# First expert layer computed as tokens by features, with the gates applied to each expert's sum on VectorE

## The chip, the cores and the metric

The kernel runs on the eight cores of one Trainium2 chip. Each core takes 4 of the 32 batches and all the weights; the cores don't talk to each other, and the host only lays out and packs the inputs. The metric is the device time of the slowest core, in microseconds (us).

## The reference

Two layers, each a cross attention and a mixture of experts, both added to x through a tanh gate. B = 32 batches of T = 128 tokens with D = 128 features; the context has 77 tokens a batch.

```
x = x + tanh(g_xattn[0]) * attn16(layernorm(x), ctx)        # 16 heads, rotary, softmax, Wo
x = x + tanh(g_ffn[0])   * moe0(layernorm(x))
x = x + tanh(g_xattn[1]) * attn1(layernorm(x), ctx)         # one head, biases
x = x + tanh(g_ffn[1])   * moe1(layernorm(x))

moe0(u): cont = sigmoid(u @ W_enc + b_enc) @ W_s2c + b_s2c              # 64 features
         probs = softmax(cont @ Wr + br); gate = top 2 of 8, made to sum to 1
         h = relu(cont @ W1[e] + b1[e])                                 # 8 experts, 128 hidden
         out = sum_e gate[e] * (h @ W2[e] + b2[e])                      # 64 features
         layernorm(sigmoid(out @ W_c2s + b_c2s) @ W_dec + b_dec) * ln_g + ln_b
moe1(u): 8 SwiGLU experts of 85 hidden, top 4 by gate, and a shared one; eo = (silu(u @ W1) * (u @ W2)) @ W3
```

## The kernel before

All queues are written out by hand: each engine has one program, and waits on semaphores. A core's 4 batches form two groups of 256 tokens (g = 0, 1). The 16-head attention runs first for all batches (until about 40 us). Then the layers run for group 0 and group 1 in a staggered order:

- **front(g)**: norm of x, encoder, tanh, `c32` (64 features twice, features by tokens) and its split into a high and a low part `cs` (`front_input`, `front_high`, `front_input_low`), the router's logits, and the router's gates on VectorE (`vector_gates`), which TensorE turns (`front_gates`) and ScalarE keeps in `gt0` (`front_keep`).
- **experts of moe0**: for expert n of both groups (n = 0 to 15) TensorE makes `hidden(n)` (two matmuls, hidden features by 256 tokens), ScalarE the `relu(n)`, TensorE spreads the gate over 128 rows by a selection matrix (`spread_gate0(n)`), VectorE multiplies the two (`gated0(n)`), and TensorE adds `W2[e]` times this to `bank_y` (`expert_out(n)`). `expert_bias` adds b2 by the gates.
- **tail(g)**: split of the sum (`tail_high`, `tail_low`), TensorE's spikes, tanh, decode, norm (`d_norm`, its inverse on GpSimd), and the sum into x (`tail_centre`, `tail_add`).
- **a(g)**: the one-head attention: norm, rows, turn, `a_queries`, `a_scores`, `a_shift`, `a_exps`, `a_turn_weights`, `a_attend`, `a_residual`.
- **b(g)**: norm, rows (`b_rows`), turn (`b_turn`), copies (`b_high`), low part (`b_low`), and the second router.
- **the loop**: 24 chunks of 128 hidden units for each group: `up(n)` makes the chunk's two projections with three matmuls each (weights and input split into high and low parts), ScalarE the silu, VectorE the product, and `down(n - 3)` multiplies by w3. The group's other work, and group 1's tail, a and b, stand between the chunks.

The weights of the second layer come in pieces of 128x768 through a ring of eight buffers. `piece_high_(i)` on ScalarE rounds a piece, `piece_low_(i)` on GpSimd makes the rest of it; the semaphore `piece_low` counts them in order. `keep_warm(bank, n)` issues n matmuls on zeros. A norm's inverse is taken by GpSimd (lines 125 and 128), so a norm goes from VectorE to GpSimd and back. Names in the rows: `bank` is any PSUM bank, `gated` and `si` are buffers of the loop that the expert stage uses as well, `l_a_xn`, `l_b_xn` the rows of the norms of a and b, `l_x` the copy of the turned b rows, `l_pt` that of the turned attention weights, `we` is `we2`, `wsl`/`wsh` the parts of W1 and b2.

ScalarE loads a new table of functions ahead of its first silu, by hand at line 885, in the midst of the relus of group 1.

Of the kernel before, what the change touches and what calls it, by code (L numbers as in the profile page):

```python
# [11 lines left out]
NB = 2  # L12
# [304 lines left out]
def build(nc, x_d, ctxt_d, gates_d, wa_d, rows_d, const_d, ws_d, wf_d, wl_d, sel0_d, sel1_d, w1_d, w2_d, w3_d, out_d):  # L317
    with ExitStack() as ctx:
# [23 lines left out]
        sel0 = sb("sel0", [128, E0 * 128], F32R)  # L342
# [14 lines left out]
        def ws_parts(name, i, n=128):  # L357
# [10 lines left out]
        wf_in, wl_in, sel0_in, sel1_in = (signal(f"{n}_in", 16) for n in ("wf", "wl", "sel0", "sel1"))  # L368
# [7 lines left out]
        sel0_zeroed, parts_zeroed, sel1_zeroed, rows_zeroed = (  # L376
            signal("sel0_zeroed"), signal("parts_zeroed", 2), signal("sel1_zeroed"), signal("rows_zeroed", 2))
# [27 lines left out]
        z_made, g_made, r_ready, hp_ready, y_made = (  # L405
            signal(n, E0) for n in ("z_made", "g_made", "r_ready", "hp_ready", "y_made"))
# [46 lines left out]
        r, hp = si, gated[:, 0:3, :]  # L453
# [40 lines left out]
        bank_z, bank_g, bank_y, bank_c = banks[0:2], banks[2:4], banks[4], banks[5]  # L494
# [53 lines left out]
        with nc.Block() as block:  # L548
# [41 lines left out]
            def _(pool):  # L590
# [39 lines left out]
                nc.gpsimd.memset(sel0[:, :].bitcast(F32), 0.0).then_inc(sel0_zeroed.sem, 1)  # L630
                nc.gpsimd.memset(router0.parts[:, :, :], 0.0).then_inc(parts_zeroed.sem, 1)
                nc.gpsimd.memset(router1.parts[:, :, :], 0.0).then_inc(parts_zeroed.sem, 1)
                pool.wait_ge(sel0_zeroed.sem, 1)
                nc.gpsimd.dma_start(sel0[0:2 * E0, :], sel0_d.bitcast(F32R)).then_inc(sel0_in.sem, 16)
# [11 lines left out]
                pool.wait_ge(c_ready.sem, 1)  # L646
                piece_low_(2)
                piece_low_(small)
# [7 lines left out]
                for i in range(small + 1, small + 4):  # L656
                    piece_low_(i)
# [5 lines left out]
                pool.wait_ge(tot_steps.sem, tot_steps.upto(0))  # L663
                piece_low_(small + 4)
# [13 lines left out]
            def _(act):  # L678
# [49 lines left out]
                def relu(n):  # L728
                    act.wait_ge(z_made.sem, n + 1)
                    if n >= 2:  # L730
                        act.wait_ge(hp_ready.sem, n - 1)
                    nc.scalar.activation(r[:, n % 2, :], bank_z[n % 2][:, 0:GT], ACT.Relu, bias=wcol("b1", n % E0, 1))\
                        .then_inc(r_ready.sem, 1)

                def tail_high(g):
                    act.wait_ge(y_made.sem, y_made.upto(g))
# [117 lines left out]
                router0.scalar_exp(nc, act, 0)  # L854
                act.wait_ge(v1_made.sem, 1)
                nc.scalar.copy(v1[:, :], bank_s[1][0:S, :]).then_inc(v1_ready.sem, 1)
                turned(B - 1)
                nc.scalar.mul(gl.rearrange("p a d -> p (a d)"), wf[:, WF["ln_g"][0]:WF["ln_b"][1]], tg[:, 2:3])\
                    .then_inc(gl_ready.sem, 1)
                piece_high_(small)  # L860
                front_keep(0)
                for e in range(E0):
                    relu(e)
                    if e in (3, 5, 7):
                        piece_high_(small + (e - 1) // 2)
                tail_high(0)
                front_turned(1)
                tail_tanh(0)
# [4 lines left out]
                piece_high_(small + 5)  # L873
                router0.scalar_exp(nc, act, 1)
                after_attention0(act)
                a_turned_rows(0)
                a_queries(0)
                relu(E0)
                relu(E0 + 1)
# [3 lines left out]
                relu(E0 + 2)  # L883

                nc.scalar.activation(table[:, :], tg[:, 0:1], ACT.Silu)
                for e in range(3, E0 - 1):
                    relu(E0 + e)
                b_high(0)
                relu(2 * E0 - 1)
# [33 lines left out]
            def _(dve):  # L923
# [242 lines left out]

                def output(b):
# [63 lines left out]
                output_inverse(B - 1)  # L1231
                front_logits(0)
                output_divide(B - 1)
                router0.vector_gates(nc, dve, 0)
                front_input_low(0)
                residual0(B - 1)
                front_norm(1)
                for e in range(E0):
                    gated0(e)
                    if e == 4:  # L1240
                        front_rows(1)
                tail_low(0)
                dve.wait_ge(d_made.sem, 1)
                d_norm.vector_moments(nc, dve, 0)
                for t in range(NB):
                    tail_centre(0, t)
                tail_add(0)
                a_norm_(0)
                front_input_low(1)
# [3 lines left out]
                router0.vector_gates(nc, dve, 1)  # L1253
                a_shift(0)
                gated0(E0)
                a_totals(0)
                gated0(E0 + 1)
                a_residual(0)
                b_norm_(0)
                gated0(E0 + 2)  # L1260
                gated0(E0 + 3)
                b_rows(0)
                for e in range(4, E0 - 1):
                    gated0(E0 + e)
                b_low(0)
                gated0(2 * E0 - 1)
# [63 lines left out]
            def _(pe):  # L1330
# [135 lines left out]
                def spread_gate0(n):  # L1466
                    g, e = divmod(n, E0)
                    if n == 0:
                        pe.wait_ge(sel0_in.sem, 16)
                    if e == 0:  # L1470
                        pe.wait_ge(router0.ready.sem, g + 1)
                    if n >= 2:
                        pe.wait_ge(hp_ready.sem, n - 1)
                    nc.tensor.matmul(bank_g[n % 2][:, 0:GT], sel0[:, e * 128:(e + 1) * 128], gt0[:, g, :], start=True,  # L1474
# [426 lines left out]
```

## Time and profile before

| what | value |
|---|---|
| time, median of 3 runs | 143.04 us (142.95 to 143.07) |
| the profiled execution | 142.92 us |
| its span, core 3 | 141.1 us (cores: 140.6 to 141.1) |
| TensorE busy | 131.0 us |
| VectorE busy | 103.3 us |
| ScalarE busy | 71.8 us |
| GpSimd busy | 54.1 us |

The profile is that of one execution on the slowest core, and counts from the first instruction. A busy time is the union of an engine's instructions; matmuls overlap, so that the durations of single ones add up to more. The operations of VectorE and ScalarE overlap a little too: the next starts some 0.1 us ahead of the end of the one before where it needn't wait for it. In a timeline row "x2" means two instructions in a row, merged, and the brackets give the idle time before the row and what ended it.

### The profile page before, as it was taken

The page shows a single profiled execution, that of the slowest core. Times are in us where ns is not written, and L with a number is a line of the kernel's source. Part 1 is how long each engine was busy: PE and PEld are TensorE (multiplying, and loading weights), DVE is VectorE, ACT ScalarE, POOL GpSimd, SP SyncE. Part 2 cuts the span into 40 slices and gives each one's busy share as a digit, 9 for nine tenths or more (in the row PEclk, how much of TensorE's full clock was granted, in tenths as well). Part 3 has the DMA queues.
Part 4 walks back from the last instruction along what each step waited for, and adds up shares of the span by engine and source line. Part 5 has one row for each costly group of instructions (what it writes and reads, how often), then busy time and mean ns, then how long its engine had stood idle before and what let it go on. Part 6 is the DMA issues. An engine that isn't in the chain of part 4 may idle for free.

```text
span 141.1 us, 3065 instructions; the slowest of 8 cores (140.6 to 141.1 us)
## 1 busy us (share of the span) xinstructions
PE 131.0 (93%) x1013; PEld 112.5 (80%) x1013; DVE 103.3 (73%) x343; ACT 71.8 (51%) x169; POOL 54.1 (38%) x65
## 2 busy tenths in 40 slices
PE   6986999998898999898999999979999999999992
PEld 2464788887674887545798999979999999999992
DVE  0489999988649761594968798699869757766673
ACT  3053799897666695635854754333333333322330
POOL 8406688989261879722660166300200000000000
DMA  4759995123000198000000000000000010000001
GB/s 121 170 108 285 300 292 208 26 88 116 0 0 0 13 359 217 37 0 2 5 0 0 0 0 0 5 2 2 0 5 0 5 37 0 0 7 0 0 0 37
DMA packets 4929, 8.64 MB, mean 61 GB/s; under 512 B 655, under 2 KB 2704, under 8 KB 4896
## 3 DMA queue, kind: packets, MB, share of 16 engines
q1 hardware_dynamic: 4690, 8.10, 19.9%
q0 software_dynamic: 80, 0.29, 0.8%
q8 instruction: 8, 0.13, 0.4%
q14 instruction: 7, 0.06, 0.2%
q10 hardware_dynamic: 144, 0.07, 0.2%
HBM read 8.19 MB, written 0.26 MB: 60 GB/s over the span
## 4 chain that ended last, share of the span: by engine, by line
PE 65%; POOL 13%; issue 9%; DVE 7%; ACT 4%; DVEq 0%; POOLq 0%; ACTq 0%
PE bank L1635 14%; POOL a_p L595 9%; PE bank L305 8%; PE bank L306 8%; PE bank L307 8%; PE bank L1334 5%; PE bank L1490 4%; POOL l_sel L645 2%; PE bank L1345 2%; PE bank L1474 2%; POOL wsl L600 1%; PE bank L1614 1%; PE bank L1515 1%; PE bank L1462 1%; DVE x L1143 1%
## 5 line engine op out<-in xcount | busy, mean ns | idle before, releaser
L795 ACT ACTIVATE si<-bank 128x256 f32<-128x256 f32 x48 | 18.5, 385 | 32.3 <-PE bank L307 32.3
L1635 PE MATMUL bank<-l_w,gated 128*128 128x128 f32 x192 | 28.6, 274 | 0.0
L1116 DVE TENSOR_TENSOR gated<-bank,si 128x256 f32<-128x256 f32 x48 | 20.2, 420 | 7.2 <-ACT si L795 5.9
L1635 PEld LDWEIGHTS bank<-l_w,gated 128*128 128x128 f32 x192 | 25.1, 190 | 0.0
L305 PE MATMUL bank<-xh,w1l 128*128 128x256 f32 x48 | 17.9, 373 | 0.0
L595 POOL TENSOR_TENSOR a_p<-a_p 77x512 f16<-77x512 f32 x13 | 14.8, 1153 | 2.1 <-ACT a_p L686 1.8
L1334 PE MATMUL bank<-idle 128*128 128x512 bf16 x37 | 12.8, 461 | 1.2 <-DVE idle L1173 1.2
L306 PE MATMUL bank<-xl,w1h 128*128 128x256 f32 x48 | 13.6, 282 | 0.0
L307 PE MATMUL bank<-xh,w1h 128*128 128x256 f32 x48 | 13.5, 281 | 0.0
L307 PE MATMUL bank<-xh,w2h 128*128 128x256 f32 x48 | 13.4, 279 | 0.0
L305 PE MATMUL bank<-xh,w2l 128*128 128x256 f32 x48 | 13.4, 278 | 0.0
L306 PE MATMUL bank<-xl,w2h 128*128 128x256 f32 x48 | 13.4, 278 | 0.0
L1345 PE MATMUL bank<-a_kb,a_qz 128*128 128x308 f32 x32 | 11.7, 452 | 1.3 <-DVE a_qz L1164 1.1
L600 POOL TENSOR_TENSOR w1l<-ring,w1h 128x768 fp32r<-128x768 f32 x4 | 7.3, 1830 | 9.7 <-DVE router_parts L289 7.0
L683 ACT ACTIVATE a_p<-bank 77x512 f32<-77x512 f32 x16 | 9.5, 593 | 2.9 <-PE bank L1356 1.9
L1143 DVE SCALAR_TENSOR_TENSOR x<-bank,l_gx,x 128x128 f32<-128x128 f32 x32 | 9.6, 342 | 0.9 <-PE bank L1635 0.5
L1126 DVE TENSOR_TENSOR gated<-bank,gated 128x256 f32<-128x256 f32 x16 | 6.7, 420 | 4.6 <-PE bank L1614 4.5
L1356 PEld LDWEIGHTS bank<-const,a_ss 128*77 128x77 f32 x64 | 7.9, 146 | 2.7 <-DVE a_ss L943 0.4
L1356 PE MATMUL bank<-const,a_ss 128*77 128x128 f32 x64 | 9.6, 273 | 0.3 <-ACT a_p L686 0.3
L686 ACT ACTIVATE a_p<-bank 77x512 f16<-77x512 f32 x16 | 9.4, 586 | 0.0
L306 PEld LDWEIGHTS bank<-xl,w1h 128*128 128x128 f32 x48 | 9.2, 192 | 0.1
L1490 PE MATMUL bank<-gated,we 128*128 128x256 f32 x32 | 9.3, 384 | 0.0
(214 smaller groups left out, 315.1 us busy)
## 6 DMA issues: line engine op xcount, KB each, us to landing
ring<-in_w SPq DMA_DIRECT2D x8, 384.0 KB, 9.5
l_w<-in_w SPq DMA_DIRECT2D x4, 384.0 KB, 6.7
wf<-in_wf SPq DMA_DIRECT2D x1, 526.5 KB, 4.9
ring<-in_ws SPq DMA_DIRECT2D x2, 256.0 KB, 5.9
we<-in_ws SPq DMA_DIRECT2D x1, 512.0 KB, 7.1
a_wa<-in_wa SPq DMA_DIRECT2D x3, 128.0 KB, 4.1
wl<-in_wl SPq DMA_DIRECT2D x1, 265.0 KB, 6.3
x<-in_x SPq DMA_DIRECT2D x1, 256.0 KB, 3.1
```

Of the source, the lines that this page charges most:

```text
L305: nc.tensor.matmul(out, w_low, m_high, start=start, stop=False)
L306: nc.tensor.matmul(out, w_high, m_low, start=False, stop=False)
L307: return nc.tensor.matmul(out, w_high, m_high, start=False, stop=stop)
L595: nc.gpsimd.tensor_tensor(p2[:, u % 4, :], p32[:, u % 2, :], p1[:, u % 4, :], ALU.subtract)\
L795: nc.scalar.activation(si[:, n % 2, :], bank_h1[n % 2][:, 0:GT], ACT.Silu).then_inc(si_ready.sem, 1)
L1116: nc.vector.tensor_tensor(out, bank_h2[n % 2][:, 0:GT], si[:, n % 2, :], ALU.mult)\
L1143: nc.vector.scalar_tensor_tensor(out=x[:, b, :], in0=sum_at(k, t), scalar=tg[:, 3:4] if e is None else gx[:, g, t, e:e + 1], in1=x[:, b, : ...
L1334: nc.tensor.matmul(bank[:, :], idle[:, 0:128], idle[:, :], start=True, stop=True)
L1345: nc.tensor.matmul(bank_s[u % 2][:, 0:NQ * S].rearrange("t (j s) -> t j s", j=NQ), qz[:, c, b * T:(b + 1) * T], kb[:, :, b, :], start=True ...
L1356: last = nc.tensor.transpose(bank_t[u % 2][0:S, j * T:(j + 1) * T], ss[:, u % 3, j, :], ident)
L1490: nc.tensor.matmul(bank_y[:, 0:GT], we2[:, e * 2 * M0:(e + 1) * 2 * M0], hp[:, n % 3, :], start=False, stop=e == E0 - 1).then_inc(y_made.s ...
L1635: made = nc.tensor.matmul(sum_at(k, t), ag[:, n % 4, t * T:(t + 1) * T], w3[:, c * 128:(c + 1) * 128], start=first and (final or t == 0), ...
```

## The change

The experts' second product is turned round. In the kernel before, the gate multiplies the relu (features by tokens), and TensorE sums over the experts in PSUM. In the changed kernel TensorE multiplies the relu, as the stationary operand, by `W2[e]` for each half of 128 tokens, which gives tokens by 64 features in one of three banks, and VectorE multiplies this by the token's gate (a scalar for each partition) and adds it to `acc`. The last expert writes its sum twice side by side (`acc_twice`), and `expert_sum` turns that through the identity into `bank_y`, where b2 by the gates was added before. `spread_gate0`, `gated0`, the selection matrix `sel0`, its memset and its DMA are gone. As the gates are no longer needed for the products, the first relus of a group stand ahead of the router's exponentials on ScalarE. The low parts of pieces 4, 5 and 6 move from GpSimd to VectorE, between `tail_low(0)` and the decoded rows' norm; the order of the other work around the experts is written anew on all four engines.

```diff
 def relu(n):
     act.wait_ge(z_made.sem, n + 1)
-    if n >= 2:
-        act.wait_ge(hp_ready.sem, n - 1)
+    if n >= 3:
+        act.wait_ge(y_made.sem, n - 2)
...
-def gated0(n):
-    dve.wait_ge(r_ready.sem, n + 1)
-    dve.wait_ge(g_made.sem, n + 1)
-    if n >= 3:
-        dve.wait_ge(y_made.sem, n - 2)
-    nc.vector.tensor_tensor(hp[:, n % 3, :], bank_g[n % 2][:, 0:GT], r[:, n % 2, :], ALU.mult)\
-        .then_inc(hp_ready.sem, 1)
+def add_expert(n):
+    g, e = divmod(n, E0)
+    if e == 0:
+        dve.wait_ge(router0.steps.sem, router0.steps.upto(g, 7))
+    dve.wait_ge(y_made.sem, n + 1)
+    for t in range(NB):
+        made, gate = bank_e[n % 3][:, t * M0:(t + 1) * M0], router0.d[:, t, e:e + 1]
+        if e == 0:
+            last = nc.vector.tensor_scalar(acc[:, t, :], made, gate, None, ALU.mult)
+        else:
+            out, so_far = acc[:, t, :], acc[:, t, :]
+            if e == E0 - 1:
+                out = acc_twice[:, g, t, :].rearrange("p (a m) -> p a m", a=2)
...
+            dve.wait_ge(y_summed.sem, y_summed.upto(g, NB * (e - 1) + t + 1))
+            last = nc.vector.scalar_tensor_tensor(out=out, in0=made, scalar=gate, in1=so_far,
+                                                  op0=ALU.mult, op1=ALU.add)
+        last.then_inc(y_summed.sem, 1)
...
+def piece_low_by_vector(i):
+    dve.wait_ge(piece_high.sem, i + 1)
+    dve.wait_ge(piece_low.sem, i)
+    nc.vector.tensor_tensor(piece(low_of, i), came(i), piece(high_of, i).bitcast(F32), ALU.subtract)\
+        .then_inc(piece_low.sem, 1)
...
-def spread_gate0(n):
...
 def expert_out(n):
     g, e = divmod(n, E0)
-    pe.wait_ge(hp_ready.sem, n + 1)
-    nc.tensor.matmul(bank_y[:, 0:GT], we2[:, e * 2 * M0:(e + 1) * 2 * M0], hp[:, n % 3, :], start=False,
-                     stop=e == E0 - 1).then_inc(y_made.sem, 1)
+    if n == 0:
+        pe.wait_ge(we2_in.sem, 16)
+    elif n == 1:
+        pe.wait_ge(router0.logits.sem, 1)
+    elif n == 2:
+        pe.wait_ge(o_sum.sem, B)
+    else:
+        pe.wait_ge(y_summed.sem, NB * (n - 2))
+    pe.wait_ge(r_ready.sem, n + 1)
+    for t in range(NB):
+        last = nc.tensor.matmul(bank_e[n % 3][:, t * M0:(t + 1) * M0], r[:, n % 3, t * T:(t + 1) * T],
+                                we2[:, e * 2 * M0:e * 2 * M0 + M0], start=True, stop=True)
+    last.then_inc(y_made.sem, 1)
+def expert_sum(g):
...
+    pe.wait_ge(y_summed.sem, y_summed.upto(g))
+    for t in range(NB):
+        last = nc.tensor.matmul(bank_y[:, t * T:(t + 1) * T], acc_twice[:, g, t, :], ident, start=False,
+                                stop=t == NB - 1, skip_group_check=True)
+    last.then_inc(sum_turned.sem, 1)
```

VectorE, group 0, in the new order: `front_input_low(0)`, `front_logits(0)`, the gates, `add_expert` 0 to 2, `residual0(3)`, `front_norm(1)`, `add_expert` 3 to 5, `front_rows(1)`, `add_expert` 6 and 7, `tail_low(0)`, the three low parts, `d_norm`, `tail_centre`, `front_input_low(1)`, `tail_add(0)`. GpSimd makes the low part of piece 3 behind the two biases that `front_rows(1)` lets go, and `piece_low_by_vector(4)` waits for it.

On ScalarE, in group 1, from the router's exponentials to the copy of the turned b rows. Before (lines 732 the relus, 144 the copies of turned rows, 761 the queries, 773 the exponentials):

```order
L238 ACTIVATE router_ex<-router_d 128x16
L144 COPY l_a_xt<-bank 128x256
L761 ACTIVATE l_qt<-bank,bqs 128x256
L732 ACTIVATE si<-bank,wf 128x256 x2
L300 CAST gt<-bank 128x256
L773 ACTIVATE l_ex<-l_ss 128x154
L779 COPY l_pt<-bank 77x256
L732 ACTIVATE si<-bank,wf 128x256
L885 ACT_TABLE_LOAD
L885 ACTIVATE table<-tg 128x1
L732 ACTIVATE si<-bank,wf 128x256 x4
L144 COPY l_x<-bank 128x256
```

Now (727 the relus, 756 the queries, 689 a piece's rounding):

```order
L144 COPY l_a_xt<-bank 128x256
L727 ACTIVATE gated<-bank,wf 128x256
L756 ACTIVATE l_qt<-bank,bqs 128x256
L727 ACTIVATE gated<-bank,wf 128x256 x2
L300 CAST gt<-bank 128x256
L768 ACTIVATE l_ex<-l_ss 128x154
L774 COPY l_pt<-bank 77x256
L885 ACT_TABLE_LOAD
L885 ACTIVATE table<-tg 128x1
L689 CAST w2h<-ring 128x768
L727 ACTIVATE gated<-bank,wf 128x256 x3
L144 COPY l_x<-bank 128x256
```

Two relus went ahead of the exponentials, one stands between the copy and the queries, and three are left behind the table load, with a piece's rounding ahead of them.

On TensorE, group 1, from the turn of the attention rows to the scores. Before:

```order
L139 MATMUL bank<-const,l_a_xn 128x128 x2
L1334 MATMUL bank<-idle 128x512
L1527 MATMUL bank<-l_a_xt,wl 128x256
L1334 MATMUL bank<-idle 128x512 x2
L1536 MATMUL bank<-kt,l_qt 128x77 x2
```

Now (1483 and 1484 are `hidden`, 1499 is `expert_out`):

```order
L139 MATMUL bank<-const,l_a_xn 128x128 x2
L1483 MATMUL bank<-cs,wsl 128x256
L1484 MATMUL bank<-cs,wsh 128x256
L1499 MATMUL bank<-we,gated 128x64 x2
L1553 MATMUL bank<-l_a_xt,wl 128x256
L1483 MATMUL bank<-cs,wsl 128x256
L1484 MATMUL bank<-cs,wsh 128x256
L1355 MATMUL bank<-idle 128x512 x2
L1562 MATMUL bank<-kt,l_qt 128x77 x2
```

The product of the group's third expert now stands ahead of the query matmul, and hidden products take the place of idle matmuls.

On VectorE, group 1, from the attention's residual to the low part of the b rows. Before (1001 is `gated0`, 133 the rows, 152 the low part):

```order
L1085 SCALAR_TENSOR_TENSOR x<-bank,tot,x 128x128 x2
L110 BN_STATS b_norm_stats<-x 128x6 x2
L114 BN_AGGR b_norm_mv<-b_norm_stats 128x2 x2
L1001 TENSOR_TENSOR gated<-bank,si 128x256 x2
L133 TENSOR_SCALAR l_b_xn<-x,b_norm_mv,b_norm_work 128x128 x2
L1001 TENSOR_TENSOR gated<-bank,si 128x256 x3
L152 TENSOR_TENSOR xl<-bank,xh 128x256
```

Now (1012 is `add_expert`):

```order
L1097 SCALAR_TENSOR_TENSOR x<-bank,tot,x 128x128 x2
L110 BN_STATS b_norm_stats<-x 128x6 x2
L114 BN_AGGR b_norm_mv<-b_norm_stats 128x2 x2
L1012 SCALAR_TENSOR_TENSOR acc<-bank,router_d,acc 128x64 x4
L1012 SCALAR_TENSOR_TENSOR acc_twice<-bank,router_d,acc 128x128 x2
L133 TENSOR_SCALAR l_b_xn<-x,b_norm_mv,b_norm_work 128x128 x2
L152 TENSOR_TENSOR xl<-bank,xh 128x256
```

All eight experts of the group now stand ahead of the rows; before, two stood between the norm and the rows, and the others behind them.

## Rows read from the trace of the kernel before

**Rows 1.** The page: its first line, and the engines' busy time.

```profile
span 141.1 us, 3065 instructions; the slowest of 8 cores (140.6 to 141.1 us)
...
PE 131.0 (93%) x1013; PEld 112.5 (80%) x1013; DVE 103.3 (73%) x343; ACT 71.8 (51%) x169; POOL 54.1 (38%) x65
```

**Rows 2.** Busy time by stretch, core 3: us, engines' busy (x instructions), clock, DMA.

```profile
62.00:74.00 12.00, 11.08 (x65) 8.26 (x64) 8.68 (x34) 7.42 (x18) 5.27 (x5) 1.00 0.01 2
74.00:108.00 34.00, 33.01 (x278) 32.24 (x276) 28.34 (x109) 14.70 (x39) 7.03 (x9) 1.00 0.01 1
```

**Rows 3.** Timeline from 62 to 75 us: start, us, engine, line, operation, [idle before].

```profile
62.12 0.60 DVE L133 TENSOR_SCALAR l_a_xn<-x,a_norm_mv,a_norm_work 128x128 f32<-128x128 f32 x2
...
63.22 0.37 ACT L144 COPY l_a_xt<-bank 128x256 f32<-128x256 f32 x1 [0.92 <-PE bank L139]
...
64.38 0.47 ACT L761 ACTIVATE l_qt<-bank,bqs 128x256 f32<-128x256 f32 x1 [0.79 <-PE bank L1527]
...
65.61 0.32 DVE L1041 TENSOR_REDUCE top<-bank 128x2 f32<-128x154 f32 x1 [0.93 <-PE bank L1536]
...
67.23 0.37 ACT L779 COPY l_pt<-bank 77x256 f32<-77x256 f32 x1 [0.58 <-PE bank L1550]
...
68.41 0.61 DVE L1085 SCALAR_TENSOR_TENSOR x<-bank,tot,x 128x128 f32<-128x128 f32 x2
...
71.06 0.60 DVE L133 TENSOR_SCALAR l_b_xn<-x,b_norm_mv,b_norm_work 128x128 f32<-128x128 f32 x2 [0.63 <-POOL b_norm_work L128]
...
72.47 0.36 ACT L144 COPY l_x<-bank 128x256 f32<-128x256 f32 x1
...
73.80 0.47 PE L305 MATMUL bank<-xh,w1l 128*128 128x256 f32 x1
```

**Rows 4.** Timeline of ScalarE from 56 to 74 us.

```profile
59.11 0.83 ACT L694 CAST w1h<-ring 128x768 fp32r<-128x768 f32 x1
59.83 0.84 ACT L694 CAST w2h<-ring 128x768 fp32r<-128x768 f32 x1
...
67.99 1.28 ACT L885 ACT_TABLE_LOAD   x1
...
69.40 0.46 ACT L732 ACTIVATE si<-bank,wf 128x256 f32<-128x256 f32 x1
```

**Rows 5.** Timeline of VectorE and GpSimd in three pieces from 38 to 59 us.

```profile
37.55 0.69 DVE L951 TENSOR_TENSOR a_p<-a_p 77x512 f16<-77x512 f32 x1
...
50.84 0.59 DVE L133 TENSOR_SCALAR f_xn<-x,f_norm_mv,f_norm_work 128x128 f32<-128x128 f32 x2
...
52.89 1.81 POOL L600 TENSOR_TENSOR w2l<-ring,w2h 128x768 fp32r<-128x768 f32 x1
...
57.21 0.50 DVE L110 BATCH_NORM_STATS2 d_norm_stats<-bank 128x6 f32<-128x128 f32 x2 [2.59 <-PE bank L1515]
...
57.74 0.25 DVE L114 BATCH_NORM_AGGREGATE d_norm_mv<-d_norm_stats 128x2 f32<-128x6 f32 x2
...
58.33 0.19 POOL L125 TENSOR_SCALAR d_norm_work<-d_norm_mv 128x2 f32<-128x2 f32 x1
```

**Rows 6.** TensorE and ScalarE near 71 us in the timeline; last, the chain's row.

```profile
70.63 0.47 PE L1462 MATMUL bank<-cs,wsl 128*128 128x256 f32 x1
...
71.25 0.47 ACT L732 ACTIVATE si<-bank,wf 128x256 f32<-128x256 f32 x1 [0.57 <-PE bank L1463]
...
72.95 0.55 PE L1567 MATMUL bank<-wl,l_x 128*128 128x8 f32 x4
...
70.55 0.43 PE bank L1490 x2
```

**Rows 7.** Timeline of TensorE from 74 to 77 us, the loop's first two chunks.

```profile
74.69 1.02 PE L1490 MATMUL bank<-gated,we 128*128 128x256 f32 x4
75.37 0.47 PE L305 MATMUL bank<-xh,w1l 128*128 128x256 f32 x1
...
76.64 0.39 PE L1497 MATMUL bank<-ys,wsl 128*128 128x256 f32 x1 [0.22 <-DVE ys L1006]
```

More of the change, by code:

```diff
@@ L655, in _ @@
                 ffn_bias(1)
-                for i in range(small + 1, small + 4):
-                    piece_low_(i)
+                piece_low_(small)
                 d_norm.pool_inverse(nc, pool, 0, exponent)
@@ L872, in _ @@
                 piece_high_(small + 4)
-                piece_high_(small + 5)
+                relu(E0)
+                relu(E0 + 1)
                 router0.scalar_exp(nc, act, 1)
@@ L882, in _ @@
                 a_turned(0)
-                relu(E0 + 2)
                 nc.scalar.activation(table[:, :], tg[:, 0:1], ACT.Silu)
-                for e in range(3, E0 - 1):
+                piece_high_(small + 5)
+                for e in range(5, E0):
                     relu(E0 + e)
                 b_high(0)
-                relu(2 * E0 - 1)
                 for n in range(G * CH):
@@ L1464, in hidden, with expert_out @@
                         .then_inc(z_made.sem, 1)
-                def spread_gate0(n):
+                def expert_out(n):
                     g, e = divmod(n, E0)
                     if n == 0:
[L1469 to L1474, printed above, removed]
-                                     stop=True).then_inc(g_made.sem, 1)
@@ L1478, in expert_bias @@
+                    last.then_inc(y_made.sem, 1)
+                def expert_sum(g):
+                    pe.wait_ge(router0.ready.sem, g + 1)
                     if g == 0:
                         pe.wait_ge(piece_low.sem, small)
-                        pe.wait_ge(we2_in.sem, 16)
-                    if g:
+                    else:
                         pe.wait_ge(ys_ready.sem, g)
                     high, low = ws_parts("b2", 0)
-                    nc.tensor.matmul(bank_y[:, 0:GT], low, gt0[:, g, :], start=True, stop=False)
@@ L1493, in tail_spikes @@
+                    nc.tensor.matmul(bank_y[:, 0:GT], high, gt0[:, g, :], start=False, stop=False, skip_group_check=True)
+                    pe.wait_ge(y_summed.sem, y_summed.upto(g))
+                    for t in range(NB):
+                        last = nc.tensor.matmul(bank_y[:, t * T:(t + 1) * T], acc_twice[:, g, t, :], ident, start=False, stop=t == NB - 1,
+                                                skip_group_check=True)
+                    last.then_inc(sum_turned.sem, 1)
                 def tail_spikes(g):
@@ L1708, in _ @@
                 values()
+                hidden(0)
+                keep_warm(bank_y, 1)
+                hidden(1)
+                keep_warm(bank_y, 1)
+                expert_out(0)
+                hidden(2)
                 out_turn(B - 1)
[L1710 removed]
+                expert_out(1)
+                hidden(3)
                 out_project(B - 1)
[L1712 removed]
+                expert_out(2)
+                hidden(4)
+                keep_warm(bank_y, 1)
                 front_gates(0)
[L1714 to L1724 removed]
+                for e in range(3, E0):
+                    expert_out(e)
+                    if e + 2 < E0:
+                        hidden(e + 2)
                 front_turn(1)
+                expert_sum(0)
                 tail_decode_rows(0)
```

140 lines of the change are left out of this document (64 added, 76 removed).

## The prediction

> **What bounds the kernel now.** I read the page first, then the table by stretches, then the timeline. The page gives 141.1 us of span with TensorE busy for 131.0 of them [rows 1]; the profiled execution took 142.92 us, so 1.8 us lie around the span, and it stands 0.12 us below the median of 143.04. The table by stretches tells what limits each part. From 74 us on TensorE is busy for 33.01 of 34 us, with 278 matmuls recorded, about 0.12 us each: this is the second expert layer, a loop that only TensorE's work sets [rows 2]. From 62 to 74 no engine is full (11.1, 8.7, 7.4 and 5.3 of 12 us), and the timeline shows why: a chain in which each step waits for the one before [rows 3]. In order: attention rows on VectorE at 62.12, their copy on ScalarE at 63.22, scaled queries at 64.38, the scores' maximum at 65.61, the turned weights' copy at 67.23, the residual at 68.41, the last norm's rows at 71.06, the copy at 72.47, the loop's first matmul at 73.80. A reader should see that each start is some 0.04 us behind an end, TensorE's matmuls lying between. So the time is fixed by two sums: when the loop starts, and how much TensorE does from then on.
>
> **The first stage (group 0, 42 to 57 us).** The products run on the first three relus before the gates exist, which takes work forward, but the gates come some 0.5 us later, as their exponentials stand behind two relus on ScalarE. The remaining five relus have two piece copies between them, at 0.72 us each from start to start [rows 4]. I put the sixth expert's sum at 50.7 and with it the rows of the next norm, which now stand behind it. Before they stand at 50.84 [rows 5], so I keep that time; its bounds are 49.8 (GpSimd's inverse) and 51.5. What follows decides: GpSimd adds two biases and then makes one low part, at the place of the row at 52.89, 1.81 us [rows 5], so it ends at 54.6. The three low parts on VectorE wait for this one. Their price has no row; a difference of 512 elements from SBUF takes 0.69 us [rows 5], 256 more at the same pace (0.53 us for 512) give 0.96, so three with their waits take 2.9 us and end at 57.5. The bounds for one are 0.56 (no more than the 512 without its fixed part) and 1.2. Before, the decoded rows' norm starts at 57.21 after 2.59 us in which VectorE had nothing [rows 5]: that gap was the cover, and the three parts overrun it by **+0.3**. Its inverse on GpSimd started at 58.33, 0.34 behind VectorE's end at 57.99 [rows 5], since GpSimd still worked on its own low parts; I count half of that as this wait: **-0.2**. The low part of the second group's input, moved into the wait for this inverse, is covered by it. The attention rows thus start at 62.2. The selection matrix that goes (a memset and a DMA on GpSimd near 12 us) gives nothing: GpSimd then sat idle for ScalarE. The weights of the last layer leave SP's queue after the last residual, a microsecond later than before, and are wanted only at 80 us.
>
> **The queries.** ScalarE now issues a relu behind the copy of the attention rows, and TensorE an expert's product that waits for this relu, ahead of the query matmul. In its queue stand behind that wait the queries, the scores, and all that follows. Before, nothing stood between the copy and the queries. The relu takes 0.47 [rows 6], of which I count 0.4 as ScalarE's operations overlap by some 0.1, and the product 0.43 for its two halves [rows 6]: **+0.8**. The product's price: it now streams 64 columns, two token halves with two passes each, and no row has 64. Four matmuls of 8 columns take 0.55 us from the first start to the last end; less some 0.2 for the last one's own way through they start 0.10 apart. Those of 256 take 0.21 each [rows 6]. The weights they load are as wide as before. I take 0.11 for each, 0.44 together; the bounds are 0.40 and 0.88. The page "TensorE: Matmul & The Clock Gate" of the Trainium skill, section "Back-to-back issue gap", puts an isolated matmul of up to 64 columns at about 60 cycles, 25 ns; by that figure alone a product would be an estimated 0.1 us, and the sum would fall by about 1 us. The row of 8 columns speaks against it: its starts are 0.10 us apart. The three experts' sums ahead of the scores' maximum, on VectorE, take 1.3 us after the gates, which end at 64.7 (0.93 us of idle time ahead of 65.61 [rows 3]). A 128x64 operation from PSUM has no row; a pair of 128x128 takes 0.61 [rows 3], and I take 0.22 for one, between 0.15 and 0.3. They end near 66.1. The maximum itself is wanted 0.9 us later than before, at 66.5, so the idle time covers them. The weights' copy had 0.1 us of TensorE's work in its way, which goes: the copy ends at 67.60 + 0.1 + 0.8 - 0.1 = 68.4.
>
> **The last norm's rows.** This is the largest term. They stand on VectorE behind the sums of experts 5, 6 and 7 of the group, and the relus of these stand on ScalarE behind the table load and now a piece copy too. From the copy's end: 0.02 to the load, 1.41 from its start to the next real instruction (67.99 to 69.40), 0.72 for the piece, 0.47 for relu 5: 2.62 us [rows 4]. Relu 7 can't follow at once, since its hidden product waits for relu 5 and stands behind expert 5's product: 0.05 + 0.44, then 0.62 from a hidden product's first start to its relu (70.63 to 71.25) [rows 6], the relu 0.47, 0.05, expert 7's product 0.44 and its end 0.2, and 0.52 of VectorE for the last sum. That is 2.8 us. The rows start 2.62 + 2.8 = 5.4 us behind the weights' copy. Before they started 71.06 - 67.60 = 3.46 behind it: **+1.9**. The residual and the norm with its inverse, on their own way, 0.8 later than before like the copy, would have them ready at about 71.9, so they wait for the sum, not for GpSimd.
>
> **Down to the loop.** Between these rows and the loop lie 2.74 us before (71.06 to 73.80). In the attention stage the like step, rows to copy, took 1.10 us, here 1.41, as a relu stood in ScalarE's way; and the first load waited 0.2 behind a product on TensorE. Both obstacles are gone: **-0.5**. The turning of the sum fits between the rows' turn and the low part. The loop's start is 73.80 + 0.1 + 0.8 - 0.1 + 1.9 - 0.5 = 76.0. From the loop go two products, 0.68 us (74.69 to 75.37) [rows 7]: **-0.7**. TensorE's wait for the group's spikes in it (the start at 76.64 [rows 7]) shrinks by about **-0.1**: the sum is ready sooner, but ScalarE's copy of it stands behind the first gates.
>
> **Sum**: +0.3 - 0.2 + 0.8 - 0.1 + 1.9 - 0.5 - 0.7 - 0.1 = +1.4 us. 142.92 + 1.4 = 144.3; the median stood 0.12 above the profiled time: **144.4 us**, 1.0% slower. Its own range is 143.7 to 145.2.
>
> **The rivals.**
> *Cheap products and low parts* (0.11). If a 64-column product takes a quarter of the old one, three of them on the path give back 1.0 us; if the low parts take 0.56, another 0.5, after which the decoded rows are the last to come. For it: fewer columns; against it: the 8-column row. It gives 143.4 or, with both, 142.9.
> *The relus hold nothing* (0.11), the other side. ScalarE is busy for 7.4 of 12 us in this stage [rows 2]. If it gets through its relus in its idle gaps, so that the product ahead of the queries is over before the copy is needed, and the last sum ends before the inverse, the terms +0.8 and +1.9 vanish, and the loop starts at 73.4: -1.3 us, 141.7. It decides from the point where relu 5 ends before 69.0, that is, ahead of the table load's end; the queue's order speaks against it.
> *TensorE slows down* (0.12). Every row shows a granted clock of 1.00, the higher of its two levels (2.4 GHz) [rows 2]. Before, the copies of idle matmuls fill TensorE; now it has nearly 2 us without work ahead of relu 5 and is about half empty up to the loop. If the granted clock goes to 1.2 GHz there, 0.12 us a matmul becomes 0.24, and 3 us of the loop at that pace cost 1.5, the products on the chain 0.4: 146.3. The same page of the Trainium skill, Part 1, says that activity releases the throttle, and that idling brings it back; whether this gap is enough no row shows.
> *The terms cancel* (0.05): half of the second hold and cheap products; within 0.2%, 143.0.
>
> **How the numbers follow.** The forecast has 0.61. The range, 142.9 to 146.0, leaves out the second rival and the upper end of the third. Slower by over 0.2% (0.29 us, about what a measurement of this kernel can tell from no change): forecast, clock rival and most of the first, 0.80; within 0.2%: the rest of the first and the fourth, 0.08; faster: 0.12.
>
> **What would show it.** The three low parts in a row on VectorE at about 0.96 each, ending at 57.5; a query matmul 1.5 us behind the copy's start rather than 0.4; the last sum's pair directly ahead of the norm's rows, which start near 73.8, with a wait on TensorE's last product before it and ScalarE's table load and piece copy before that; the loop's first matmul near 76.0. I am wrong if the norm's rows start before 73, if a product takes less than 0.3 us, if the granted clock falls below 1.00, or if the loop's stretch is more than 1 us shorter than before.

## The result, and the profile after

| kernel | time, median | ratio to before, 95% interval | longest span |
|---|---|---|---|
| before | 143.05 us (142.95 to 143.07) | | 141.1 |
| changed | 147.33 us (146.64 to 147.98, 4 runs) | 1.030 [1.026, 1.035] | 144.9 to 146.0 |

The change makes the kernel 3.0% slower: 4.3 us, where 1.4 were forecast. 147.33 lies outside the range, 142.9 to 146.0.

The page of the changed kernel has a row that the page of before lacks, as nothing was to be seen there. PEclk is TensorE's granted clock in tenths, a digit for each 3.6 us:

```profile
span 145.9 us, 3134 instructions; the slowest of 8 cores (143.8 to 146.0 us)
...
PE   6877999997999899779599999997999999999992
...
PEclk9999999999999959999855799999999999999999
```

This is core 1. Core 3, the longest, has the second of the two dips alone. Its table by stretches (us, length, busy time and count of each engine, granted clock, DMA):

```profile
68.00:70.00 2.00, 1.85 (x14) 1.65 (x14) 1.51 (x8) 1.47 (x2) 1.13 (x1) 1.00 0.00 0
70.00:72.00 2.00, 0.37 (x3) 0.40 (x3) 0.99 (x6) 1.84 (x5) 1.48 (x3) 0.93 0.00 0
72.00:74.00 2.00, 2.00 (x10) 1.93 (x11) 0.53 (x3) 0.47 (x1) 0.10 (x1) 0.50 0.04 8
...
80.00:82.00 2.00, 2.00 (x11) 1.94 (x10) 1.80 (x7) 0.53 (x2) 0.00 (x0) 0.51 0.00 0
82.00:84.00 2.00, 2.00 (x21) 2.00 (x19) 0.78 (x5) 1.77 (x4) 0.00 (x0) 1.00 0.00 0
```

TensorE has 0.37 us of work from 70 to 72 us, and from 71.7 us on it runs for 10 us at 0.50, the lower level (1.2 GHz). Before, the clock was 1.00 there [rows 2]. What made the empty stretch stands in the timeline of core 3 (start, us, engine, line, operation, idle time before and what ended it), whose rows answer to [rows 3 to 5]:

```profile
53.10 1.81 POOL L599 TENSOR_TENSOR w1l<-ring,w1h 128x768 fp32r<-128x768 f32 x1
...
55.02 0.96 DVE L1182 TENSOR_TENSOR w2l<-ring,w2h 128x768 fp32r<-128x768 f32 x1 [0.53 <-POOL w1l L599]
...
57.14 0.96 DVE L1182 TENSOR_TENSOR w2l<-ring,w2h 128x768 fp32r<-128x768 f32 x1
...
58.13 0.50 DVE L110 BATCH_NORM_STATS2 d_norm_stats<-bank 128x6 f32<-128x128 f32 x2
...
62.56 0.60 DVE L133 TENSOR_SCALAR l_a_xn<-x,a_norm_mv,a_norm_work 128x128 f32<-128x128 f32 x2 [0.21 <-POOL a_norm_work L128]
...
63.66 0.37 ACT L144 COPY l_a_xt<-bank 128x256 f32<-128x256 f32 x1 [1.06 <-PE bank L139]
...
63.93 0.48 ACT L727 ACTIVATE gated<-bank,wf 128x256 f32<-128x256 f32 x1
...
64.55 0.63 PE L1499 MATMUL bank<-we,gated 128*128 128x64 f32 x4 [0.77 <-ACT gated L727]
...
65.71 0.47 ACT L756 ACTIVATE l_qt<-bank,bqs 128x256 f32<-128x256 f32 x1 [1.30 <-PE bank L1553]
...
68.51 0.37 ACT L774 COPY l_pt<-bank 77x256 f32<-77x256 f32 x1 [0.53 <-PE bank L1576]
...
68.90 1.28 ACT L885 ACT_TABLE_LOAD   x1
...
70.30 0.82 ACT L689 CAST w2h<-ring 128x768 fp32r<-128x768 f32 x1
...
71.02 0.83 ACT L727 ACTIVATE gated<-bank,wf 128x256 f32<-128x256 f32 x2
...
71.39 0.70 POOL L128 TENSOR_TENSOR b_norm_work<-b_norm_work,exponent 128x2 f32<-128x2 f32 x1
...
71.63 1.00 PE L1499 MATMUL bank<-we,gated 128*128 128x64 f32 x4 [1.75 <-ACT gated L727]
...
74.94 0.61 DVE L1012 SCALAR_TENSOR_TENSOR acc_twice<-bank,router_d,acc 128x128 f32<-128x128 f32 x2 [0.52 <-PE bank L1499]
75.47 0.59 DVE L133 TENSOR_SCALAR l_b_xn<-x,b_norm_mv,b_norm_work 128x128 f32<-128x128 f32 x2
...
78.38 0.56 PE L305 MATMUL bank<-xh,w1l 128*128 128x256 f32 x1
...
78.73 0.41 PE L306 MATMUL bank<-xl,w1h 128*128 128x256 f32 x1
...
78.95 0.41 PE L307 MATMUL bank<-xh,w1h 128*128 128x256 f32 x1
```

The forecast order is all there: three low parts of 0.96 us behind GpSimd's one, a relu and a product ahead of the queries, then table load, piece copy, relus, last sum and, with no gap, the norm's rows at 75.47, though GpSimd had the inverse at 72.09. New is what hangs on the same chain: TensorE has nothing for 1.75 us ahead of relu 5's product, and where its clock is 0.50 the loop's matmuls start 0.22 apart (78.73, 78.95) where they were 0.12.

### The profile page after: what moved, and what is told of

Same layout as the page of the kernel before. It is cut to its first block, busy times and chain, and to the rows that moved or that the text cites. A ratio compares the mean times of both kernels' runs of the same rounds, so it can differ in the third digit from the quotient of the medians.

```text
span 145.9 us, 3134 instructions; the slowest of 8 cores (143.8 to 146.0 us)
## 1 busy us (share of the span) xinstructions
PE 133.3 (91%) x1032; PEld 117.4 (80%) x1032; DVE 107.3 (74%) x362; ACT 71.4 (49%) x169; POOL 47.2 (32%) x60
## 4 chain that ended last, share of the span: by engine, by line
PE 66%; POOL 11%; DVE 9%; issue 5%; ACT 5%; DMA 2%; DVEq 0%; ACTq 0%; POOLq 0%
PE bank L1660 13%; POOL a_p L594 8%; PE bank L305 8%; PE bank L306 8%; PE bank L307 8%; PE bank L1499 5%; DMA x<-in_x 2%; PE bank L1355 2%; PE bank L139 2%; PE bank L1366 2%; PE bank L1431 1%; PE bank L1515 1%; PE bank L1483 1%; ACT gated L727 1%; PE bank L1639 1%
## 5 line engine op out<-in xcount | busy, mean ns | idle before, releaser
L1499 PE MATMUL bank<-we,gated 128*128 128x64 f32 x64 | 10.4, 294 | 3.5 <-ACT gated L727 3.2
L1499 PEld LDWEIGHTS bank<-we,gated 128*128 128x128 f32 x64 | 9.4, 210 | 4.7 <-issue 3.9
L1355 PE MATMUL bank<-idle 128*128 128x512 bf16 x32 | 11.2, 452 | 1.2 <-DVE idle L1191 1.2
L305 PEld LDWEIGHTS bank<-xh,w1l 128*128 128x128 f32 x48 | 9.5, 197 | 0.0
```

Source lines behind the costliest of these rows:

```text
L305: nc.tensor.matmul(out, w_low, m_high, start=start, stop=False)
L1355: nc.tensor.matmul(bank[:, :], idle[:, 0:128], idle[:, :], start=True, stop=True)
L1499: last = nc.tensor.matmul(bank_e[n % 3][:, t * M0:(t + 1) * M0], r[:, n % 3, t * T:(t + 1) * T], we2[:, e * 2 * M0:e * 2 * M0 + M0], start ...
```

## The experiments

Each is compared with the kernel before, which ran beside it at 143.03 to 143.06 us (longest span 141.3 in the mean). Theory T1: two costs add up, the order (late first stage, hold at the queries, hold at the last sum) and a clock that falls because the order leaves TensorE without work. T2: the clock's fall belongs to something else, or it costs little. T3, and what else the expectations name, are other bounds for single steps.

**The clock: idle matmuls in the empty stretch.**

```diff
                 hidden(E0 + 6)
+                keep_warm(bank_y, 8)
                 expert_out(E0 + 5)
```

> The changed kernel with eight idle matmuls (0.22 us each, 1.75 us) in the stretch in which TensorE waits for the relu behind the table load; nothing else is touched. Theory one: this empty stretch lets the granted clock fall to 0.50 for some 10 us, which costs about 3 us, and the queues' order costs the rest (about 1.9). Then the clock stays at 1.00, the last norm's rows start near 74.4, the loop near 76.6, and the time is 144.3 to 145.3. Rival: the lower clock comes from the emptier stage as a whole, or costs little, and the order costs it all: the clock still falls, or the time stays at 146.5 or more.

Measured: 145.92 us (ratio 1.020 [1.018, 1.021]), the clock at 1.00 through the stage:

```profile
70.00:72.00 2.00, 2.00 (x12) 1.06 (x11) 0.77 (x5) 1.63 (x4) 1.36 (x3) 1.00 0.00 0
...
74.00:76.00 2.00, 1.47 (x13) 1.31 (x12) 0.90 (x5) 0.65 (x2) 1.15 (x1) 1.00 0.00 0
```

So 1.4 us of the 4.3 were the clock, given back with work added and not taken away; in spans it is more, the longest falls from 145.5 to 143.4 in the mean of four runs. The rows (74.2) and the loop (76.4) start where theory one put them; the time, 145.92, lies above its 145.3 and below the rival's 146.5, since with the clock kept this kernel is 2.9 us slower than before, and not 1.9. It also shows the order without the clock. Its timeline on core 0:

```profile
57.89 0.50 DVE L110 BATCH_NORM_STATS2 d_norm_stats<-bank 128x6 f32<-128x128 f32 x2
...
62.33 0.60 DVE L133 TENSOR_SCALAR l_a_xn<-x,a_norm_mv,a_norm_work 128x128 f32<-128x128 f32 x2 [0.21 <-POOL a_norm_work L128]
...
68.28 0.37 ACT L774 COPY l_pt<-bank 77x256 f32<-77x256 f32 x1 [0.53 <-PE bank L1576]
...
74.18 0.59 DVE L133 TENSOR_SCALAR l_b_xn<-x,b_norm_mv,b_norm_work 128x128 f32<-128x128 f32 x2
...
76.36 0.38 PE L305 MATMUL bank<-xh,w1l 128*128 128x256 f32 x1
...
78.37 0.39 PE L1523 MATMUL bank<-ys,wsl 128*128 128x256 f32 x1 [0.37 <-DVE ys L1018]
```

and the same core of the kernel before (core 3 in the rows ahead of the prediction runs 0.3 us later throughout):

```profile
56.90 0.50 DVE L110 BATCH_NORM_STATS2 d_norm_stats<-bank 128x6 f32<-128x128 f32 x2 [2.59 <-PE bank L1515]
...
61.81 0.60 DVE L133 TENSOR_SCALAR l_a_xn<-x,a_norm_mv,a_norm_work 128x128 f32<-128x128 f32 x2
...
66.92 0.37 ACT L779 COPY l_pt<-bank 77x256 f32<-77x256 f32 x1 [0.58 <-PE bank L1550]
...
70.76 0.60 DVE L133 TENSOR_SCALAR l_b_xn<-x,b_norm_mv,b_norm_work 128x128 f32<-128x128 f32 x2 [0.64 <-POOL b_norm_work L128]
...
73.49 0.47 PE L305 MATMUL bank<-xh,w1l 128*128 128x256 f32 x1
...
76.32 0.39 PE L1497 MATMUL bank<-ys,wsl 128*128 128x256 f32 x1 [0.23 <-DVE ys L1006]
```

**The clock from the other side: the kernel before without the 14 idle matmuls of 59.8 to 66 us.**

```diff
-                keep_warm(bank_y, 6)
...
-                keep_warm(bank_y, 3)
...
-                keep_warm(bank_y, 1)
...
-                keep_warm(bank_y, 2)
...
-                keep_warm(bank_y, 1)
...
-                keep_warm(bank_y, 1)
```

> The kernel before without its 14 idle matmuls between 59.8 and 66 us, and nothing else: its products, sums and queues stay as they are. T1, the clock follows TensorE's emptiness alone, whatever the form of the products: the granted clock goes to 0.50 for several us somewhere in 60 to 75, and the time rises by 1 to 3 us, to 144 to 146. T2, the fall belongs to the new form (products of 64 columns, the spell without work ahead of relu 5 only marks its place): the granted clock stays at 1.00 and the time at 142.8 to 143.1.

Measured: 145.76 us (1.020 [1.018, 1.021]). Without 14 matmuls on zeros the kernel is 2.7 us slower, and all 32 cores of the four runs lose the clock (0.962 to 0.964 in the mean over the span). The table of its core 5:

```profile
60.00:62.00 2.00, 0.74 (x4) 0.53 (x4) 1.83 (x11) 0.57 (x2) 1.04 (x2) 1.00 0.00 0
62.00:64.00 2.00, 1.13 (x4) 0.78 (x4) 1.79 (x9) 0.39 (x2) 0.00 (x0) 0.85 0.00 0
64.00:66.00 2.00, 1.44 (x6) 0.85 (x5) 0.38 (x3) 1.21 (x3) 0.72 (x1) 0.50 0.02 4
...
72.00:74.00 2.00, 2.00 (x9) 1.76 (x8) 1.39 (x4) 0.59 (x2) 1.28 (x2) 0.59 0.03 8
74.00:76.00 2.00, 2.00 (x16) 1.87 (x14) 0.91 (x3) 1.45 (x4) 1.10 (x1) 1.00 0.00 0
```

No wait of TensorE in it is longer than 1.28 us. T2 falls: the old products in the old order lose the clock as well.

**Half the filling:** `keep_warm(bank_y, 4)` in place of 8.

> The changed kernel with four idle matmuls rather than eight in the empty stretch ahead of relu 5 (about 0.85 us of its 1.75). T1, the empty stretch brings the clock down and any part of it left decides by its length: with 0.9 us left the granted clock stays at 1.00 in most cores, and the time is 145.2 to 145.9. T2, TensorE's low share over the whole stage decides: the clock falls as in the changed kernel for part of the cores, 146.2 to 147.3.

Measured: 146.92 us (145.9 to 147.3; 1.026 [1.023, 1.030]). In these 4 runs of 8 cores, 5 of 32 cores lost the clock (0.976 in the mean over the span, spans 144.4 to 144.6), against 26 of 32 at 0.978 or less in the changed kernel and none with eight. As the slowest core counts, 5 of 32 cost three runs of four most of the gain. T1 is right of most cores (27 of 32 keep the clock), but the time is T2's: half the fill makes the fall rarer in each core, and one core of the eight is enough to slow a run.

**The hold of the last sum: relus 5 to 7 ahead of the table load and the piece copy**, no filling.

```diff
                 a_turned(0)
+                for e in range(5, E0):
+                    relu(E0 + e)
                 nc.scalar.activation(table[:, :], tg[:, 0:1], ACT.Silu)
                 piece_high_(small + 5)
-                for e in range(5, E0):
-                    relu(E0 + e)
```

> The changed kernel with the relus of experts 5, 6 and 7 of group 1 ahead of ScalarE's table load and piece copy; no matmul added. Theory one: the load and the copy are what holds relu 5, the last sum, the norm's rows, and TensorE, whose empty stretch closes. Then the norm's rows start near 72.2 instead of 75.5, the loop near 74.5, the clock stays at 1.00, and the time is 142.5 to 143.4. Rival: the sums behind the norm are not what the rows wait for (the inverse, or the relus one behind the other): the rows start at 74 or later, and the time is 145 or more.

Measured: 143.36 us (1.002 [1.001, 1.004]). Three lines give back 4.0 of the 4.3 us, since the empty stretch and the hold were the same wait: the last sum ends at 72.0 in core 5, which kept the clock at 1.00.

```profile
71.39 0.61 DVE L1012 SCALAR_TENSOR_TENSOR acc_twice<-bank,router_d,acc 128x128 f32<-128x128 f32 x2
...
71.91 0.60 DVE L133 TENSOR_SCALAR l_b_xn<-x,b_norm_mv,b_norm_work 128x128 f32<-128x128 f32 x2
```

**The same hold from the other end: the norm's rows ahead of sums 5 to 7**, with the eight idle matmuls.

```diff
-                for e in range(5, E0):
+                b_rows(0)
+                for e in range(5, 7):
                     add_expert(E0 + e)
-                b_rows(0)
                 b_low(0)
+                add_expert(E0 + 7)
```

(and on TensorE `b_turn(0)` ahead of `expert_out(E0 + 7)`, without the two idle matmuls that stood before it, and `expert_sum(1)` behind `b_logits(0)`.)

> The kernel with eight idle matmuls, 145.92 us, with the last norm's rows on VectorE ahead of the sums of experts 5 to 7, their turn on TensorE ahead of expert 7's product, and the turning of the sum behind the logits. T1, the sum alone holds the rows: they start behind the norm's inverse, at 72.1 to 72.4, the loop starts at 74.6 to 75.2 (the copy still stands behind relu 7 on ScalarE), and the time is 144.1 to 144.8. T3, the norm itself is late or ScalarE's copy stays where it was: rows early but the loop's start within 0.4 us of 76.6, 145.5 to 145.9.

Measured: 144.61 us (1.010 [1.008, 1.012]), 1.3 us less than with the filling alone; loop start 75.11 for 76.36:

```profile
71.89 0.61 DVE L133 TENSOR_SCALAR l_b_xn<-x,b_norm_mv,b_norm_work 128x128 f32<-128x128 f32 x2 [1.10 <-POOL b_norm_work L128]
...
74.64 0.71 PE L1516 MATMUL bank<-const,acc_twice 128*128 128x128 f32 x4 [0.30 <-DVE acc_twice L1012]
...
75.11 0.37 PE L305 MATMUL bank<-xh,w1l 128*128 128x256 f32 x1
```

The rows now wait for GpSimd's inverse and come 2.3 us earlier; 1.0 of it is lost again, as the turning of the last sum stands ahead of the loop.

**The piece copy alone:** with the eight idle matmuls, `piece_high_(small + 5)` back behind `piece_high_(small + 4)`.

> The kernel with eight idle matmuls, 145.92 us, and the piece copy taken back from behind the table load to its old place ahead of the group's relus. T1, ScalarE's queue holds the last sum: relus 5 to 7 come 0.7 us earlier, and with them the rows (73.5 rather than 74.2) and the end: 145.1 to 145.3. T3, TensorE's chain of hidden products and expert products holds it: nothing changes, 145.8 to 146.0, or the copy delays relus 0 and 1 and with them the queries, 146.2.

Measured: 145.55 us (1.018 [1.016, 1.019]), a gain of 0.4 where T1 said 0.6 to 0.8 and T3 none. This one can't tell the piece copy's share: relu 5 is done 0.7 us earlier, but the idle matmuls fill TensorE until 71.2 (core 5) and now hold its product themselves. Filling that isn't sized to the gap is an obstacle.

**The queries directly behind their copy**, with the eight idle matmuls (`a_queries(0)` ahead of `relu(E0 + 2)` on ScalarE and of `expert_out(E0 + 2)` on TensorE, the third sum behind `a_shift(0)`).

> The first experiment, with the query matmul directly behind the copy of the attention rows again: the relu and the product of expert 2 of group 1 come behind the queries and the scores, and its sum behind the scores' shift. Theory one: this hold costs 0.8 to 0.9 us on the chain, but VectorE's two other sums now end near 66, so that the time falls by 0.6 to 0.9 against the first experiment. Rival: VectorE's sums hold the scores' maximum anyway, or the last sum is set by the relus and not by this chain: within 0.2 of the first experiment.

Measured: 145.37 us (1.016 [1.012, 1.020]). In core 0 the scaled queries come 2.26 us behind the attention rows for 3.15, so the hold of 0.9 is real; but the weights' copy comes only 0.22 sooner behind them (5.73 for 5.95; before 5.11). The exponentials start 1.0 us behind their shifted scores (66.05), at 67.05: ahead of them in ScalarE's queue stand a relu, which waits for its hidden product until 66.43, and the copy of the gates (66.80). The time falls by 0.55 us, just short of the 0.6 of theory one, but its interval spans 1.1 us.

**GpSimd's low part ahead of its two biases**, with the eight idle matmuls.

> The first experiment, with GpSimd's low part of piece 3 ahead of the two biases rather than behind them. Theory one: VectorE's three low parts wait for it (0.53 us in the trace after) and then hold the decoded rows' norm; they start near 54.5 and end near 57.6, and the time falls by 0.4 to 0.6 against the first experiment. Rival: the decoded rows or the second group's input decide that time, so that nothing comes of it: within 0.2.

Measured: 146.25 us (1.022 [1.021, 1.024]), no gain but 0.3 more. The timeline of its core 0 shows why nothing is gained:

```profile
50.04 1.81 POOL L599 TENSOR_TENSOR w1l<-ring,w1h 128x768 fp32r<-128x768 f32 x1
...
50.67 1.52 DVE L133 TENSOR_SCALAR f_xn<-x,f_norm_mv,f_norm_work 128x128 f32<-128x128 f32 x2
...
54.30 0.43 DVE L1018 TENSOR_TENSOR ys<-bank,ys 64x256 fp32r<-64x256 f32 x1 [1.21 <-ACT ys L734]
...
54.76 0.96 DVE L1182 TENSOR_TENSOR w2l<-ring,w2h 128x768 fp32r<-128x768 f32 x1
```

The two rows of the norm take 1.52 us on VectorE while GpSimd works on the low part; without it beside them 0.60, as in [rows 5]. With them the group's sum is late by 0.5 us (VectorE's low part of it at 54.30 for 53.81), and VectorE's three low parts, no longer held by GpSimd, start behind it at 54.76 for 54.78. The norm starts at 57.88 for 57.89. The 0.3 us more is not explained by this: 0.17 of it shows in core 0 at the attention rows (62.50 for 62.33), and the first stage's dip of the clock (see the last section) strikes 7 of 32 cores where it struck 2.

**The first stage, and a version to keep.** The next four are built on relus first. First the two reorderings together, then one idle matmul ahead of each of products 3 to 7 of group 0, then GpSimd's low part taken over by VectorE, then the loop's second tail one chunk later:

```diff
                 for e in range(3, E0):
+                    keep_warm(bank_y, 1)
                     expert_out(e)
...
-                piece_low_(small)
...
+                piece_low_by_vector(small)
                 tail_low(0)
...
-                    if n == 1:
+                    if n == 2:
                         tail_spikes(1)
```

> Two theories of what is left of the slowdown once the relus stand ahead of the table load (that kernel took 143.36 us, +0.2% on before). T1, the order alone: the second part of it, the relu and the product ahead of the query matmul, still costs; with the queries directly behind their copy the last norm's rows come 0.3 to 0.5 us earlier, at about 71.5, and the time is 142.7 to 143.1. T2, the queries are hidden: the shift of the scores and the copy of the turned weights then wait for something else, and the time stays at 143.3 to 143.5.

> As the kernel before it in this list, with one idle matmul ahead of each product of experts 3 to 7 of the first group. T1, the half clock that some cores show from 52 to 55 us comes from TensorE's emptier 48 to 52: no core shows 0.50 there, and the slowest core of a run gains 0.2 to 0.5 us, 142.3 to 142.8. T2, these dips have nothing to do with this stretch: they stay as often as before, and the idle matmuls cost nothing or up to 0.3 us.

> The kernel of 143.09 us (relus first, queries first, idle matmuls in the first stage) with the low part that GpSimd makes behind its two biases moved to VectorE's wait ahead of the sum's own low part. T1, what made the first stage late is that VectorE's three low parts wait for GpSimd's one (1.81 us): VectorE's four are over some 0.4 us earlier, the decoded rows' norm starts at 57.4 to 57.5 rather than 57.9, and the time is 142.6 to 142.8. T3, the decoding or the encoder's rows bind there too: the norm starts within 0.15 us of 57.9, and the time is 143.0 to 143.2.

> The kernel before it in this list, with the second group's spikes, decoding and their two steps on ScalarE and VectorE one chunk later in the loop. T1, the 0.56 us in which TensorE waits for the group's sum in the loop is a stall that the next chunk's matmuls can fill: 0.3 to 0.5 us less than the kernel before it in this list, 142.2 to 142.5. T3, the later decoding delays the second group's norm and through it a later chunk: no gain, or up to 0.3 us more.

| kernel | time | ratio to before | longest span, mean |
|---|---|---|---|
| relus first (above) | 143.36 us (9 runs) | 1.0022 [1.0008, 1.0037] | 141.5 |
| relus and queries first | 143.25 us (12 runs) | 1.0017 [1.0008, 1.0025] | 141.3 |
| and idle matmuls in the first stage | 143.09 us (11 runs) | 0.9999 [0.9990, 1.0008] | 141.2 |
| and the fourth low part on VectorE | 142.96 us (11 runs) | 0.9997 [0.9989, 1.0006] | 141.0 |
| and the second tail a chunk later | 142.59 us (12 runs) | 0.9968 [0.9957, 0.9978] | 140.6 |

Putting the queries first gives 0.1 us of time, which is within the noise, and 0.3 of span, the least that T1 had; the time T1 named (142.7 to 143.1) isn't reached. The idle matmuls take away the dips of the clock in the first stage (see the last section), as T1 said, but not the time it named: 143.09 where it had 142.3 to 142.8, with the longest span at 141.25 and 141.22. The fourth low part gives 0.1 us of time, again within the noise, and 0.2 of span, less than T1 said. It moves the norm's start on core 0 from 57.91 to 57.55, near the 57.4 to 57.5 of T1, but only 0.17 of it reaches the attention rows (62.34 to 62.17), as the router's work on VectorE stands ahead of them. The last takes away TensorE's wait for the group's sum in the loop (0.56 us in the second kernel of the table). Its core 0:

```profile
76.08 0.28 PE L307 MATMUL bank<-xh,w2h 128*128 128x256 f32 x1
...
76.20 0.39 PE L1524 MATMUL bank<-ys,wsl 128*128 128x256 f32 x1
```

This version gives 0.4 us more in time and in span, as T1 said, and is the one that beats the kernel before, by 0.3%. Its last step isn't part of the change and wasn't tried on the kernel before, where the same wait is 0.23 us.

## Why the prediction was wrong

The direction and the places were right, the time was not. **The step that failed is that the sum holds no term for TensorE's clock**: the fall stood beside the forecast as the rival "TensorE slows down", with a chance of 0.12, as another way for things to go. It was a consequence of the forecast, and the prediction's own sign of being wrong, a granted clock below 1.00, came (26 of 32 cores). The text itself says that TensorE "now has nearly 2 us without work ahead of relu 5", and the forecast's largest term, the rows behind relus 5 to 7, is made of that same wait; where the one came true the other was there to come true on top. Its size was about right: 0.4 + 1.5 us were named, the filling gives back 1.4 in the median and 2.0 us of core 0's span (144.8 to 142.8). Of these 2.0 in core 0, 0.7 lie between the norm's rows and the loop and 1.1 in the loop's start; 0.2 lie ahead of 68.3 us, before the clock fell, and are not its work. Forecast plus rival would have read 146.3, still 1.0 short.

The second miss is a term's size. By steps, on core 0 of the kernel with eight idle matmuls (order without clock) against core 0 of before:

| step | forecast | measured | from |
|---|---|---|---|
| decoded rows' norm | +0.3 | +0.99 | 56.90, 57.89 |
| its inverse sooner | -0.2 | -0.47 | 4.91, 4.44 to the attention rows |
| queries, up to the weights' copy | +0.7 | +0.84 | 5.11, 5.95 |
| last norm's rows behind the copy | +1.9 | +2.06 | 3.84, 5.90 |
| down to the loop | -0.5 | -0.55 | 2.73, 2.18 |
| in the loop, to the spikes | -0.8 | -0.82 | 2.83, 2.01 |
| sum | +1.4 | +2.05 | |

Five of six are within 0.3 us. The first was mis-sized by 0.7: in core 3 of the changed kernel GpSimd's low part starts 0.2 later than forecast and takes the same 1.81 as in [rows 5], and VectorE's three start 1.06 apart, not 0.96, as the duration was counted and not the way from start to start, so that the norm starts at 58.13 for the forecast 57.5. The two first terms together, +0.1 forecast, are +0.5. From 141.3 us, the kernel before's longest span in the mean, +2.05 for the order and +2.0 for the clock give 145.35, and the mean of the longest spans is 145.5. The steps are those of one core in one run, so the last 0.1 can't be placed.

Of the other rivals, cheap products are refuted: four matmuls of 64 columns start 0.11 apart and take 0.55 to 0.63 us, as costed from the row of 8 columns. The page "TensorE: Matmul & The Clock Gate" of the Trainium skill, section "Back-to-back issue gap", gives some 25 ns from start to start for an isolated matmul of up to 64 columns, and says that in a stream of weight loads and matmuls both set the spacing. The 0.11 measured is such a stream's, and it decides. "The relus hold nothing" is refuted by the queue: relu 5 ends at 71.5, not before 69.0. "The terms cancel" falls with the first two: the second hold came whole (+2.06) and the products weren't cheap.

## What to carry to other kernels

When a forecast leaves an engine empty for longer, ask at once what that emptiness does to the clock of TensorE, and add it to the forecast's own sum rather than holding it as an alternative. A kernel with idle matmuls in it has told you that someone paid for this before: the moves that reorder work around them must be costed with them. And look first for the wait that two costs share; here three lines on ScalarE gave back 4.0 of 4.3 us.

## What the runs showed of the hardware

- The changed kernel's TensorE has one wait of 1.75 us, and the clock fell in it or behind it: at 70.7 us in core 2, where work came only at 71.2, at 71.7 in core 3, and at 74.0 in core 0, where TensorE had been at work again for 2.4 us. In the kernel before without its idle matmuls no wait is longer than 1.28 us, TensorE is busy for 3.3 of the 6 us from 60 to 66 in core 5, and the clock fell in every core. It stayed at 0.50 for up to 10 us, with TensorE busy for most of it, and then came back to 1.00.
- A second dip of some 3 us, at 51.6 to 55 us, shows in single cores of kernels with the new first stage (core 1 above, whose clock is 0.953 in the mean), where TensorE is busy for 1.6 and 1.8 of 2 us in the stretches from 48 to 52. With relus and queries first, 7 of 96 cores fell to 0.988 in the mean, and their spans are 0.4 us longer than the others'; with an idle matmul ahead of each of those products, none of 272 in the three kernels that have them. It isn't what the 0.16 us between these two kernels are, as their longest spans are the same; that difference lies around the span.
- GpSimd's 128x768 difference beside VectorE's rows of the norm made these take 1.52 us for 0.60, and they ended 0.34 us behind it (51.85, 52.19). Of the two, one took 1.27 us and the other 0.34, so that VectorE stood still for some 0.9 us. By the Trainium skill, page "SBUF — State Buffer", section "SBUF: two separate sides", VectorE and GpSimd contend for one pair of ports when VectorE's instruction runs in a mode that uses two ports or has two inputs in SBUF, and whichever instruction takes the pair first keeps it to its end while the other blocks. The trace agrees with a block up to the end of the difference. Not every operation meets it: in the changed kernel's core 3 the residual (at 69.68 us, one input in PSUM) takes 0.61 us beside such a difference (68.87 to 70.68), as the last sum of the same size does at 74.94 with none beside it.
- About 1.8 us lie around the span in the kernel before (1.75 to 1.87), the changed and the emptied one, but 2.0 to 2.9 in 22 of the 24 runs with idle matmuls in the gap ahead of relu 5, 1.8 to 2.1 in the four kernels of the table ahead of the last, and up to 2.7 in the last version. Nothing within the span shows where this comes from. It is most of what lies between the 2.05 us of order and the 2.9 us by which the filled kernel is slower (143.03 to 145.92), and the change of clock is worth less in the time (1.4) than in the span (2.0) for the same reason. This stays open.
